# Self attention of a PixArt block: one loop of steps that runs the maxima of one group beside the scores of another

### Which function is being tuned?

```python
def mha(q, k, v):                      # self attention of blocks 0 and 1, H = 16, d = 8
    B, Nq, C = q.shape
    d = C // H
    qh = q.reshape(B, Nq, H, d)
    kh = k.reshape(B, k.shape[1], H, d)
    vh = v.reshape(B, v.shape[1], H, d)
    scores = jnp.einsum('bqhd,bkhd->bhqk', qh, kh) / jnp.sqrt(jnp.asarray(d, q.dtype))
    attn = jax.nn.softmax(scores, axis=-1)
    out = jnp.einsum('bhqk,bkhd->bqhd', attn, vh)
    return out.reshape(B, Nq, C)
...
h = layer_norm(x) * (1.0 + scale_msa) + shift_msa
q, k, v = jnp.split(h @ qkv_w + qkv_b, 3, axis=-1)
h = mha(q, k, v) @ self_o_w + self_o_b
x = x + h * gate_msa
```

### What does the change do?

The self attention stage is rewritten; all other stages are as they were. All engines now walk one list of steps: step t computes the maxima of unit t and the scores of unit n = t - 11, the value product of unit n - 1 follows in the same step. The maxima have two banks that are written again each step, the scores two times two, and the value sums and the turned maxima one each. The scores of a pair of heads are two 64-row matmuls of 100 columns on the two halves of TensorE's rows, with no zeros in the packed q; maxima likewise. The rows of a term are interleaved so that a term of all heads goes in one transfer of 128 rows (12 for a group, where there were 24 of 64 rows). The values have a 64-wide padded layout in which two accumulating matmuls put each head's own columns in place, so the masked choice on VectorE goes away. ScalarE copies the sums out of PSUM, adds the bias, and copies the turned maxima; packed q and k have three buffers, their parts and the values two.

```diff
--- before.py
+++ after.py
...
+            LATE = 3
+            NPART = 4
+            NSHIN = 2 * 16
+            NSUM = 3
+            UNITS = NG * NU
+            MAXB, SCOREB, SUM, TURN = 0, 2, 6, 7
+            VW = 64
+            V_AT = (0, 24)
+            DEN_AT = (2 * DH, 24 + 2 * DH + 1)
+            def term_rows(j):
+                return slice(j, P, DH)
+            def packed(g):
+                return 16 * sum(2 * TERMS + (2 if i >= 3 else 0) for i in range(g % 2, g + 1, 2))
...
+                kx = [st.sb(f"k_packed{s}", [P, PAIRS, GB, TOK], BF16) for s in range(3)]
+                qx = [st.sb(f"q_packed{s}", [P, PAIRS, GB, TOK], BF16) for s in range(3)]
+                kp = [[st.sb(f"k_part{s}_{i}", [P, GT], BF16) for i in range(3)] for s in range(2)]
+                qp = [[st.sb(f"q_part{s}_{i}", [P, GT], BF16) for i in range(3)] for s in range(2)]
                 zeros = st.sb("zeros", [MROWS, PAIRS, GT], BF16)
+                v = [st.sb(f"v_and_ones{s}", [TOK, GB, PAIRS, VW]) for s in range(2)]
                 prob = st.sb("prob", [TOK, 3, 2 * GT])
+                nmax = st.sb("minus_max", [TOK, GB, 2, PAIRS])
+                nmax1 = st.sb("minus_max_part", [TOK, GB, 2, PAIRS], BF16)
                 mcols = st.sb("shift_columns", [TOK, GB, 2, MROWS, PAIRS])
                 mrows = st.sb("shift_rows", [2 * MROWS * PAIRS, GT], BF16)
+                sums = [st.sb(f"sums{s}", [P, NHALF, TOK]) for s in range(2)]
                 den = st.sb("denominators", [P, NHALF, TOK])
...
+                def steps(body):
+                    for t in range(UNITS + NU + LATE + 6):
+                        body(t, t - NU - LATE)
+                def head_rows(a):
+                    return slice(a * SLOT, (a + 1) * SLOT)
...
+                        def pack(g):
+                            s = g % 3
+                            if g < 3:
+                                sp.wait_ge(set_, OPEN + 2 * g + 1)
+                            sp.wait_ge(score_ps, at((g - 2) * NU))
                             sp.sem_inc(passed, 1)
+                            if g >= 3:
+                                sp.wait_ge(zeroed, OPEN + 1)
+                                for a in range(2):
+                                    r = a * SLOT + TERMS
+                                    sp.dma_start(qx[s][r:r + MROWS, :, :, :], zeros[:, :, :]).then_inc(packed_in[g % 2], 16)
+                            for j in range(TERMS):
+                                sp.wait_ge(qparts_ready, at(g * NPART + (1, 3, 4)[Q_PART[j]]))
+                                sp.sem_inc(passed, 1)
+                                sp.dma_start(qx[s][term_rows(j), :, :, :], qp[g % 2][Q_PART[j]][:, :]).then_inc(packed_in[g % 2], 16)
+                            if g < 3:
+                                sp.wait_ge(set_, OPEN + 2 * g + 2)
+                            for j in range(TERMS):
+                                sp.wait_ge(kparts_ready, at(g * NPART + (1, 3, 4)[K_PART[j]]))
+                                sp.sem_inc(passed, 1)
+                                sp.dma_start(kx[s][term_rows(j), :, :, :], kp[g % 2][K_PART[j]][:, :]).then_inc(packed_in[g % 2], 16)
+                        def shift(g):
+                            sp.wait_ge(shift_ready, at(g + 1))
+                            sp.sem_inc(passed, 1)
                             for a in range(2):
+                                n, r = MROWS * PAIRS, a * SLOT + TERMS
+                                sp.dma_start(qx[g % 3][r:r + MROWS, :, :, :], mrows[a * n:(a + 1) * n, :]).then_inc(shift_in, 16)
+                        for g in range(2):
+                            pack(g)
+                        for g in range(NG):
+                            shift(g)
+                            if g + 2 < NG:
+                                pack(g + 2)
...
+                            if g >= 2:
+                                pool.wait_ge(packed_in[g % 2], OPEN + packed(g - 2))
+                                pool.sem_inc(passed, 1)
+                            link = Chain(pool, qparts_ready, g, NPART, own=True)
+                            split(pool, link, QT[:, bass.ds(g * GT, GT)], [p[:, :] for p in qp[g % 2]], qrest[:, :])
                             assert link.n == NPART
+                            link = Chain(pool, kparts_ready, g, NPART, own=True)
+                            split(pool, link, KT[:, bass.ds(g * GT, GT)], [p[:, :] for p in kp[g % 2]], krest[:, :])
+                            assert link.n == NPART
+                            if g == 1:
+                                for s in range(2):
+                                    pool.memset(v[s][:, :, :, :], 0.0).then_inc(v_zeroed, 1)
+                                for s in range(2):
+                                    pool.wait_ge(v_zeroed, OPEN + s + 1)
+                                    for c in DEN_AT:
+                                        pool.memset(v[s][:, :, :, c:c + 1], 1.0).then_inc(v_set, 1)
+                                pool.memset(zeros[:, :, :], 0.0).then_inc(zeroed, 1)
...
+                        def maxima(t):
+                            g, u = t // NU, t % NU
+                            if u == 0:
+                                pe.wait_ge(packed_in[g % 2], OPEN + packed(g))
+                            pe.wait_ge(max_done, at(t))
+                            for i in range(COLT):
+                                for a in range(2):
+                                    p = COLT * (u % 2) + i
+                                    mm = pe.matmul(ps[0:TOK, MAXB + a, i * TOK:(i + 1) * TOK],
+                                                   qx[g % 3][head_rows(a), p, u // 2, :], kx[g % 3][head_rows(a), p, u // 2, :],
+                                                   start=True, stop=True, tile_position=(a * SLOT, 0))
+                            mm.then_inc(max_ps, 1)
+                        def scores(n):
+                            g, u = n // NU, n % NU
+                            if u == 0:
+                                pe.wait_ge(shift_in, at((g + 1) * NSHIN))
+                            pe.wait_ge(prob_ready, at(n - 1))
+                            for i in range(COLT):
+                                for a in range(2):
+                                    p = COLT * (u % 2) + i
+                                    mm = pe.matmul(ps[0:TOK, SCOREB + 2 * (n % 2) + a, i * TOK:(i + 1) * TOK],
+                                                   kx[g % 3][head_rows(a), p, u // 2, :], qx[g % 3][head_rows(a), p, u // 2, :],
+                                                   start=True, stop=True, tile_position=(a * SLOT, 0))
+                            mm.then_inc(score_ps, 1)
+                        def turn(g):
                             pe.wait_ge(shift_chain, at((g + 1) * 3))
+                            pe.wait_ge(shift_ready, at(g))
                             for k in range(GB):
+                                tr = pe.transpose(ps[0:2 * MROWS * PAIRS, TURN, k * TOK:(k + 1) * TOK],
                                                   mcols[:, k, :, :, :].rearrange("q a i p -> q (a i p)"), ident[0:TOK, 0:TOK])
                             tr.then_inc(shift_ps, 1)
+                        def values(n):
+                            g, u = n // NU, n % NU
+                            k, h = u // 2, u % 2
+                            if u == 0:
+                                pe.wait_ge(v_ready, at(g + 1))
+                            if h == 0:
+                                pe.wait_ge(sums_read, at(n // 2))
+                            pe.wait_ge(prob_ready, at(n + 1))
+                            for a in range(2):
+                                for j in range(COLT):
+                                    mm = pe.matmul(ps[32 * j:32 * j + 32, SUM, h * TOK:(h + 1) * TOK],
+                                                   v[g % 2][:, k, COLT * h + j, V_AT[a]:V_AT[a] + 32],
+                                                   prob[:, n % 3, a * GT + j * TOK:a * GT + (j + 1) * TOK],
+                                                   start=(a == 0), stop=(a == 1), tile_position=(0, 32 * j))
+                            mm.then_inc(pv_done, 1)
+                        def step(t, n):
+                            if t < UNITS:
+                                maxima(t)
+                            if 0 <= n < UNITS:
+                                scores(n)
+                            if t % NU == 0 and 0 < t <= UNITS:
+                                turn(t // NU - 1)
+                            if 0 <= n - 1 < UNITS:
+                                values(n - 1)
+                        steps(step)
...
+                        def values_in(g):
+                            if g < 2:
+                                act.wait_ge(v_set, OPEN + 2 * g + 2)
+                            act.wait_ge(pv_done, at((g - 1) * NU))
                             act.sem_inc(passed, 1)
```

(101 more changed lines are left out.)

87 lines of the change are left out of this document (removed).

### Where does the old version spend its time?

The page is one execution under the profiler, slowest core; times in us unless marked ns, Lnnn a source line. Parts: engine busy times, 40 slices in busy tenths (PEclk is TensorE's granted clock), DMA queues, the critical chain, the costliest instruction groups (busy, mean ns, idle before and its releaser), DMA issues. The chain is left out here.

```text
span 5398.4 us, 161458 instructions
## 1 busy us (share of the span) xinstructions
PE 4386.2 (81%) x65198; PEld 2565.7 (48%) x65198; DVE 3911.3 (72%) x7518; ACT 2993.9 (55%) x6599; POOL 1914.3 (35%) x2292
## 2 busy tenths in 40 slices
PE   4565999999977465699999998778784899999997
PEld 2332555555544242455555554346552455555553
DVE  2667888888854476788888886444345888888885
ACT  1221777777752121377777776234342577777775
POOL 1103333333301211655565551000003655565550
PEclk6557999999987556799999999778896899999999
DMA  1212444444410120444444441046201444444441
GB/s 32 39 30 59 103 107 112 105 101 101 101 26 2 33 42 11 100 93 91 101 95 101 93 91 40 6 116 175 79 1 32 100 94 90 101 95 99 89 90 34
DMA packets 417658, 406.29 MB, mean 75 GB/s; under 512 B 164532, under 2 KB 334388, under 8 KB 416664
## 3 DMA queue, kind: packets, MB, share of 16 engines
q1 hardware_dynamic: 416920, 395.97, 32.6%
HBM read 131.28 MB, written 2.25 MB: 25 GB/s over the span
## 5 line engine op out<-in xcount | busy, mean ns | idle before, releaser
L1264 DVE TRANSPOSE_TENSOR_REDUCE cross_block_max<-cross_psum 128x25 f32<-128x800 f32 x2304 | 2268.1, 1005 | 395.2 <-PE cross_psum L1072 355.6
L1204 ACT ACTIVATE cross_prob<-cross_psum 128x400 f32<-128x400 f32 x4608 | 2065.4, 501 | 451.3 <-PE cross_psum L1116 278.9
L1128 PE MATMUL cross_psum<-cross_prob,cross_v_and_ones 128*32 128x200 f32 x18432 | 1274.2, 347 | 75.4 <-DVEq L556 68.1
L1072 PE MATMUL cross_psum<-cross_q_packed,cross_k_packed 64*128 64x100 bf16 x18432 | 830.7, 209 | 127.2 <-DVE cross_block_max L1264 116.9
L1072 PEld LDWEIGHTS cross_psum<-cross_q_packed,cross_k_packed 64*128 64x128 bf16 x18432 | 480.6, 95 | 921.8 <-DVE cross_block_max L1264 484.5
L1116 PE MATMUL cross_psum<-cross_q_packed,cross_k_packed 64*128 64x100 bf16 x18432 | 818.9, 205 | 56.1 <-ACT cross_prob L1204 37.0
L1116 PEld LDWEIGHTS cross_psum<-cross_q_packed,cross_k_packed 64*128 64x128 bf16 x18432 | 544.8, 94 | 171.2 <-ACT cross_prob L1204 81.0
L1018 POOL CAST cross_k_part<-cross_k_rest 128x512 bf16<-128x512 f32 x288 | 176.2, 612 | 1255.6 <-ACT cross_k_rest L1177 1255.6
L1128 PEld LDWEIGHTS cross_psum<-cross_prob,cross_v_and_ones 128*32 128x32 f32 x18432 | 366.4, 108 | 275.9 <-DVEq L556 77.4
L1095 PE MATMUL cross_psum<-cross_ctx_channels,cross_w 128*128 128x512 f32 x576 | 341.3, 677 | 37.7 <-DMA cross_ctx_channels<-in_ctx_t 25.9
L748 ACT ACTIVATE self_prob<-self_psum 100x800 f32<-100x800 f32 x128 | 105.4, 836 | 458.1 <-PE self_psum L719 458.1
(11 more groups left out here) (210 smaller groups left out, 5112.0 us busy)
## 6 DMA issues: line engine op xcount, KB each, us to landing
cross_k_packed<-cross_k_part SPq DMA_DIRECT2D x576, 384.0 KB
cross_ctx_tokens<-in_ctx_n SPq DMA_DIRECT2D x64, 704.0 KB, 4.6
attend_ctx_channels<-in_ctx_t SPq DMA_DIRECT2D x32, 722.0 KB, 8.3
cross_ctx_channels<-in_ctx_t SPq DMA_DIRECT2D x32, 704.0 KB, 5.3
attend_ctx_tokens<-in_ctx_n SPq DMA_DIRECT2D x32, 665.5 KB
cross_q_packed<-cross_q_part SPq DMA_DIRECT2D x576, 25.0 KB
self_q_packed<-self_q_part SPq DMA_DIRECT2D x192, 50.0 KB
self_k_packed<-self_k_part SPq DMA_DIRECT2D x192, 50.0 KB
```

What stands on the lines that cost most here:

```text
L1072: mm = pe.matmul(flat[:, o:o + TOK], kx[rn][rows, pr, k0:k0 + P], qx[rn][rows, pr, :], start=True, stop=True, tile_position=(a * SLOT, 0))
L1128: mm = pe.matmul(ps[32 * j:32 * j + 32, SUM, half_ * 2 * TOK:(half_ + 1) * 2 * TOK], v[rv][:, c0:c0 + 32], prob[:, k % PROBS, :, j * TOK:( ...
L1204: act.activation(prob[:, k % PROBS, a, :], ps[:, bank_of("S", u, a, r), 0:GT], ACT.Exp, scale=ISQ).then_inc(prob_ready, 1)
L1264: dve.tensor_reduce(bmax[:, u, :], flat[:, base:base + 2 * GT].rearrange("p (k i) -> p k i", i=32), AX.X, ALU.max, apply_transpose=True).t ...
```

### How long did it take before?

| what | before |
|---|---|
| median of the timed runs | 5410.63 us |
| the profiled execution's own time | 5400.56 us |
| its span in the profile | 5398.4 us |
| mean granted TensorE clock over the span | 0.872 |
| first instruction of the first self attention (a memset of GpSimd) | at 95.0 us |
| its first maxima matmul | at 131.4 us |
| its first exponential | at 160.5 us |
| its last work on VectorE | after 406.9 us |
| one unit there (four 200-column score matmuls to the next four) | 1.66 us |
| one exponential of 100 x 800 | 0.84 us |
| one product or bias addition of 128 x 200 on VectorE | 0.37 us |
| the first transfer of the first pack is issued | at 111.2 us |
| issue of one pack transfer of 64 rows | 0.62 us |
| stages of self attention | 2 (about 95 to 408 us, about 1770 to 2082 us) |

### Did it help?

New time over old: 0.9506, so faster.

The changed kernel took 5140.56 us in the median of four runs (5130.51 to 5153.22), against 5411.43 us (5406.23 to 5419.79) for the kernel before. The ratio is 0.9506, with a 95% interval of 0.9492 to 0.952: it is faster. The forecast was 5192 us, between 5145 and 5255, so the direction was right and the size was too small: 271 us were won where 219 were forecast, and the time lies just under the range. The profiled execution took 5139.64 us and its span is 5137.9 us.

A forecast was written before the change was run, and what follows sets the result against it. The busiest engine, VectorE with TensorE nearly equal, was to set a 2.5 us step; start 17, opening 19, steps 160 and tail 7 gave 203 us a stage, 110 less, twice 220 off 5410: 5192 us predicted, between 5145 and 5255.

The forecast's parts named there:

- a start of 17 us: Self attention stage: about 17 us to the first maxima, 36 before, through shorter fills and half the pack's transfers.
- 11 opening steps with maxima alone: Self attention stage, before the first scores: 11 steps of 1.7 us, 19 us in all.
- 64 steps with scores: Self attention stage, maxima and scores run at once: eight steps per group at 2.5 us, 160 us for 64.
- a tail of 7: End of a self attention stage, after the 64 steps: 7 us.
- the order, and no full engine: Old self attention: maxima, VectorE and a transfer, then scores set the time; TensorE busy 172, VectorE 177 of 273 us.
- VectorE's pair of steps: New self attention: VectorE's long step about 3.0 us, short about 1.9; 4.9 a pair with shift columns, 2.45 a step.
- Both prices behind the 2.5 us: New self attention step: VectorE 2.45 us and TensorE 2.4 us, taken together as 2.5 us.
- TensorE's step: New self attention at 1.2 GHz: eight maxima matmuls 0.72 us, scores with values near 1.66, 2.4 us in all.
- the old unit's 1.66 us: TensorE in the new self attention: scores with values stay near the old unit's 1.66 us per step.
- the stage before: Self attention stage of the kernel before the change: about 313 us, with 32.45 us a group.
- The feared way: Self attention groups wait for their packs: 40 us a group, 356 a stage, kernel 5495 us; chance of slower 0.03.
- The sum: New self attention stage: start, opening steps, 64 steps and tail add to 203 us, 110 less than before.

### Why the win was right in kind and too small in size

The main cause of the 271 us: each of the two self attentions took 315 us and now takes 183, because VectorE's round per group fell from 32.45 us to 18.85. In a group before, VectorE was busy 22.5 us and waited 10 (7.5 of them for the first value products after the shift, 1.0 for the turned maxima, the rest in short gaps); in the new steps it is busy 89% of the time, 16.8 us, and waits 2. So about 8 us of waiting and 5.7 us of work are gone per group: 13.6 times 8 groups is 109 us, and with 25 us of shorter start 134 a stage, against 132.6 measured. With the overlap of maxima and scores alone undone the kernel took 5227.7 us, with VectorE's mask and bias alone put back 5221.0, with both 5286.3, against 5140.6 for the changed kernel and 5411.4 before. Neither part is the whole: they are worth 87 and 80 us singly and 146 together. Of the rest, the shorter start is about 50 us by the traces; the halved transfers give some 17 of these, and no run separates what the shorter fills give. With both put back a group also took 28.3 us and not 32.45, about 65 us in all; how the 64-row matmuls and the later finishing of the last values share in that was not separated.

The forecast added a stage up from a start of 17 us, 11 opening steps with maxima alone (19 us), 64 steps with scores at 2.5 us each (160) and a tail of 7: 203 us. Point by point:

- That the order, and no full engine, set the time before was right in part: putting only the order back costs 87 us, and putting only VectorE's old work back costs 80. That VectorE's pair of steps would be the longest thing in the new one was right.
- **The step that failed is the term of 64 steps at 2.5 us, 160 us a stage; from the first scores to the last it took 137.8.** The 53 steps that have maxima take 2.30 us on average (2.25 in a steady pair), 10.7 us less than charged; the first four of them, before VectorE has sums to divide, take only 1.5 to 1.7 each. The last 11 have none: but for one gap of 3.4 us, in which the last shift is turned, they follow each other every 1.33 to 1.51 us and take 16.0 us where the sum charged them like the others, 27.5. Together that is 22 us a stage.
- **Both prices behind the 2.5 us were too high.** The pair on VectorE was put at 4.9 us with its share of the shift columns (3.0 and 1.9). A steady pair measured 4.50 (2.76 and 1.74), and with the shift columns 4.7, a quarter of the group's 18.85: its reduce of 1.0 us was right, and the waits around it were charged too high. TensorE's step, put at 2.4 us, measured 1.74 (3.48 us busy in a pair). For the eight maxima the prediction took 0.045 us a matmul in the cross attention (busy time over count, at 2.4 GHz), doubled it for 1.2 GHz and had 0.72 us. The profile shows them lasting 0.58 us, 0.072 each, and the scores begin 0.38 us after them, 0.048 a matmul, since the last matmuls of one burst run on beside the first of the next. Scores with values, put at the old unit's 1.66 us, took 1.36.
- What TensorE's price alone is worth is shown by the run with all 64-row matmuls of maxima and scores forced onto the same 64 rows. TensorE's step is then 2.37 us, nearly what was charged, the 53 steps take 2.50 us on average, and the kernel took 5176 us: 36 of the 51 us by which the forecast was too high, and inside the forecast's range of 5145 to 5255. Correcting that price alone would not have mended the forecast, as VectorE's 2.45 us a step stood beside it. The Trainium skill, in "TensorE: Matmul & The Clock Gate", Part 3 on row and column tiling, says that matmuls at different row groups run concurrently in the array; the trace agrees, with 0.58 us for eight on both halves and 0.92 on one.
- The start was put at 17 us to the first maxima and took 11.5 (36.4 before). The opening was put at 19 us and took 24.1: each step took 1.67 us as forecast, but the third buffer's fill, 1.39 and 2.73 us on VectorE, stood between two reduces and made that step 5.9 us. The tail took 9.6 us for 7. That these three misses cancel to 2 us is luck. The sum is 11.5 + 24.1 + 137.8 + 9.6 = 183.0 us a stage, against 203 forecast. Twice these 20 us is 40 of the 51 us by which the forecast was too high; about 5 more are the stage before, taken as 313 us and measured at 315.6.
- The feared way, a group waiting for its pack, did not happen, but was close: with 24 transfers a group in place of 12 the kernel took 5235.4 us, as TensorE stood still 7.6 us of each group for its pack. The sum credited the halved transfers with the start alone; about 17 of these 95 us are the start, and the rest is the longer group, 24.6 us. The Trainium skill, in "DMA: Bandwidth & Descriptors", section "Issuing engines are not separate DMA queues", says of the time in which the sequencer initiates a DMA that it "is usually small relative to the DMA itself". Here it was not: 24 issues in a row took 16.2 us, 0.67 us each, and the last one landed about 1.5 us later; in this kernel the measurement decides.

### What carries over to other kernels?

To price short matmuls, take the time from the start of a burst to the start of the next, not busy time over count: the latter also counts the end of the last matmuls, which runs beside the next burst. Read it in a stretch at the same granted clock. When stages that alternated are laid side by side, walk the whole list with its opening and closing steps, which have other costs than the steady ones. And when an overlap shortens a group, look again at what was hidden beside the longer group: an issue queue of 16 us was free in 32 us and is the limit in 19, so the cut in transfers and the overlap are probably worth more together than either seems alone. This last point is argued: no run has the old transfers without the overlap.

### What did the runs show of the hardware?

- One transfer of 128 rows and 100 KB was issued in about 0.62 us (six in 3.74; some sixes took up to 5.6), about the same as one of 64 rows and 50 KB, 0.62 in the kernel before and 0.66 with two transfers per term (twelve in 7.96). Between these two sizes the issue goes by the transfer and not by its rows.
- Eight 64-row matmuls lasted about the same whether issued alternately to both halves or four and four: 0.58 and 0.59 us; on one half 0.92. How the second four come to run beside the first was not settled.
- In five of the eight groups of the changed kernel's first self attention one of VectorE's three small instructions for the shift columns took 0.85 to 0.89 us (0.88, 0.89, 0.85, 0.89, 0.89), where it takes 0.20 to 0.23 in the last three, when GpSimd has no parts left to make. Each of the slow ones began about 0.1 us after a TENSOR_TENSOR of GpSimd that lasts 0.94 us, and ended within 0.1 us of its end:

```profile
178.12 0.94 POOL L533 TENSOR_TENSOR self_q_rest<-q_channels,self_q_part 128x400 f32<-128x400 f32 x1 [0.18 <-POOL self_q_part L532]
...
178.26 0.89 DVE L831 TENSOR_TENSOR self_shift_columns<-self_minus_max,self_minus_max_part 100x64 f32<-100x64 f32 x1
```

  Groups with such an instruction took 19.2 to 19.3 us, one without it 18.4. No run separates the two.
- TensorE's granted clock stayed at 0.50, 1.2 GHz, in the new steps, although TensorE was busy 93.8 of 119.9 us. In the cross attention of the kernel before, where TensorE was busy 233 of 240 us (560 to 800 us), it was 1.00.
